# Score matmuls of a cross-attention kernel in tiles of 32 rows by 64 queries instead of 32 rows by 128 queries

## The diff under test

Each score matmul is cut in two: the first takes queries 0 to 63 of the block of 128, the second queries 64 to 127. Each writes 64 partitions of the same columns of the same bank. A unit has 64 score matmuls and as many weight loads in place of 32; each streams the same 77 keys. Nothing else differs.

```diff
                 for n in range(QT):
                     for j in range(HG):
                         rows = slice(DH * j, DH * j + DH)
-                        last = nc.tensor.matmul(ps[:, j, TOKENS * n:TOKENS * n + TOKENS], q[rows, c % 2, P * n:P * n + P],
-                                                k[rows, b, g, :], start=True, stop=True)
+                        for half in range(2):
+                            at = P // 2 * half
+                            last = nc.tensor.matmul(ps[at:at + P // 2, j, TOKENS * n:TOKENS * n + TOKENS],
+                                                    q[rows, c % 2, P * n + at:P * n + at + P // 2],
+                                                    k[rows, b, g, :], start=True, stop=True)
                 last.then_inc(scores_made, 1)
```

## The program it belongs to

```python
# B=2, S=2048, D=640, 20 heads of 32 channels, context (2, 77, 1024)
q = split_heads(x @ w_q, 20)
k = split_heads(text @ w_k, 20);    v = split_heads(text @ w_v, 20)      # 69 tokens
k_ip = split_heads(ip @ w_k_ip, 20); v_ip = split_heads(ip @ w_v_ip, 20)  # 8 tokens
def sdpa(q, k, v, mask=None):
    scores = einsum('bhqd,bhkd->bhqk', q, k) / sqrt(32)
    if mask is not None:
        scores = scores + mask
    return einsum('bhqk,bhkd->bhqd', softmax(scores), v)
out = merge_heads(sdpa(q, k, v)) + merge_heads(sdpa(q, k_ip, v_ip, mask_ip(bbox)))
out = out @ w_out + b_out + x
```

## Baseline

| | before |
|---|---|
| median of 3 runs | 450.94 us (450.47 to 451.38) |
| the profiled execution's own time | 448.92 us |
| its span in the profile | 446.9 us |
| PE busy | 428.7 us, 96% |
| PEld (weight loads) busy | 334.0 us, 75% |
| DVE busy | 352.0 us, 79% |
| ACT busy | 134.4 us, 30% |
| POOL busy | 156.9 us, 35% |
| mean granted TensorE clock | 0.996 of full speed |

### One profiled run, no edit

The page is one execution under the profiler, slowest core; times in us unless marked ns, Lnnn a source line. Parts: engine busy times, 40 slices in busy tenths (PEclk is TensorE's granted clock), DMA queues, the critical chain, the costliest instruction groups (busy, mean ns, idle before and its releaser), DMA issues.

```text
span 446.9 us, 14693 instructions
## 1 busy us (share of the span) xinstructions
PE 428.7 (96%) x6690; PEld 334.0 (75%) x6690; DVE 352.0 (79%) x466; ACT 134.4 (30%) x196; POOL 156.9 (35%) x129
## 2 busy tenths in 40 slices
PE   3789989989999999999999999999999999999997
PEld 3668878867777777777777777777777777777785
DVE  2385697789888898888888998898888988888712
ACT  3235534444323322243223323332224322222200
POOL 1164222368332642254233622255324522332200
PEclk9899999999999999999999999999999999999999
DMA  8969430014213312431114211331234111121333
GB/s 304 365 208 371 150 133 4 25 50 131 79 48 121 113 55 68 121 101 48 50 54 152 95 59 50 119 97 48 72 96 137 56 48 48 50 72 49 104 136 117
DMA packets 22381, 46.97 MB, mean 105 GB/s; under 512 B 2864, under 2 KB 2992, under 8 KB 22320
## 3 DMA queue, kind: packets, MB, share of 16 engines
q1 hardware_dynamic: 21744, 45.93, 30.3%
q10 hardware_dynamic: 576, 0.12, 0.1%
HBM read 35.55 MB, written 10.49 MB: 103 GB/s over the span
## 4 chain that ended last, share of the span: by engine, by line
PE 91%; DVE 4%; DMA 1%; ACT 1%; issue 1%; ACTq 0%
PE ps L580 64%; PE ps L629 13%; PE ps L611 9%; PE ps L657 3%; DMA bias<-in_b_out 1%; DVE scratch L524 1%; PE ps L663 1%; PE ps L701 1%; ACT vt L379 1%; DVE text_max L450 1%; DVE scratch L525 1%; DVE prob L456 1%; DVE scratch L522 0%; DVE den L474 0%; ACT prob L357 0%
## 5 line engine op out<-in xcount | busy, mean ns | idle before, releaser
L321 POOL TENSOR_TENSOR prob<-prob,rden 128x1104 f32<-128x1104 f32 x40 | 82.2, 2056 | 239.4 <-DVE rden L479 239.4
L580 PE MATMUL ps<-x_hi,wq_hi 128*128 128x512 f32 x200 | 85.1, 426 | 3.1 <-DVE x_lo L537 3.1
L353 ACT ACTIVATE q<-ps 128x512 f32<-128x512 f32 x40 | 23.9, 597 | 196.0 <-PE ps L580 196.0
L580 PE MATMUL ps<-o_hi,wo_hi 128*128 128x512 f32 x200 | 82.7, 413 | 0.0
L580 PE MATMUL ps<-o_hi,wo_lo 128*128 128x512 f32 x200 | 79.0, 395 | 0.0
L580 PE MATMUL ps<-o_lo,wo_hi 128*128 128x512 f32 x200 | 78.9, 395 | 0.0
L580 PE MATMUL ps<-x_lo,wq_hi 128*128 128x512 f32 x200 | 78.9, 394 | 0.0
L580 PE MATMUL ps<-x_hi,wq_lo 128*128 128x512 f32 x200 | 78.8, 394 | 0.0
L450 DVE TENSOR_REDUCE text_max<-ps 128x16 f32<-128x1104 f32 x40 | 52.2, 1304 | 25.0 <-PE ps L611 25.0
L486 DVE STREAM_TRANSPOSE prob_t<-prob 128x1536 f32<-128x1536 f32 x40 | 70.8, 1769 | 0.0
L474 DVE TENSOR_REDUCE den<-prob 128x16 f32<-128x1104 f32 x40 | 52.0, 1299 | 15.6 <-ACT prob L357 15.6
(11 more groups left out here) (50 smaller groups left out, 394.1 us busy)
## 6 DMA issues: line engine op xcount, KB each, us to landing
stage<-in_x SPq DMA_DIRECT2D x38, 256.0 KB, 3.1
res<-in_x SPq DMA_DIRECT2D x37, 256.0 KB, 2.7
out_tiles<-res SPq DMA_DIRECT2D x37, 256.0 KB, 2.1
wk_raw<-in_w_k SPq DMA_DIRECT2D x5, 512.0 KB, 6.5
wki_raw<-in_w_k_ip SPq DMA_DIRECT2D x5, 512.0 KB, 8.5
wv_raw<-in_w_v SPq DMA_DIRECT2D x5, 512.0 KB, 7.9
wvi_raw<-in_w_v_ip SPq DMA_DIRECT2D x5, 512.0 KB, 8.8
stage<-in_w_q SPq DMA_DIRECT2D x5, 320.0 KB, 9.8
```

Source lines behind the costliest of these rows:

```text
L321: nc.gpsimd.tensor_tensor(e[:, :, 0:TEXT], e[:, :, 0:TEXT], rden[:, par, 0, :].unsqueeze(2).to_broadcast([P, QT * HG, TEXT]), ALU.mult)
L353: nc.scalar.activation(q[:, c % 2, :], ps[:, Q_BANK, :], ACT.Copy, scale=SCALE).then_inc(q_copied, 1)
L580: return nc.tensor.matmul(ps[:, bank, :], w[:, g, P * kt:P * kt + P], m[:, b, kt, :], start=(n == 0), stop=(n == 3 * KD - 1))
```

## Expected

The prediction took TensorE to bound the kernel. To 450.9 us it added 1.6 us, a 2.0 us longer fill partly given back by shorter weight loads, making 452.5 us, with a range of 447.5 to 460.0 us.

## Timing with the edit

The kernel now needs 1.7% less time.

The changed kernel takes 443.72 us (median of 4 runs, 441.82 to 443.93) beside 450.71 us before (4 runs, 450.02 to 451.38). The ratio is 0.9832, with a 95% interval of 0.9806 to 0.9857: 1.7% faster. The prediction said 452.5 us, with 447.5 to 460.0 us as its range.

The account below looks back on a forecast made before the run.

Parts of the forecast that it names:

- TensorE bounds the kernel, and each unit's scores count in full: Whole kernel: TensorE makes up 91% of the chain, so nearly every nanosecond in a unit's scores counts 40 times.
- What limits the four wide tiles: Score matmuls: each place streams 77 keys eight times before and after; streams take 1.06 us a unit, issue not binding.
- A longer fill: Start of a unit's scores: last tile begins four pairs later, 0.05 us a unit, 2.0 us, kept as 1.6 us.
- The way to the other side: Scores: 128-column loads pace tiles, shorter ones interleave better; 1.06 to 0.95 us a unit, 446.5 us; chance of faster 0.28.
- The slow side: Scores: fixed cost per load in a row group shows at 64 pairs; 0.2 us a unit, 459 us; chance of slower 0.45.

## Afterwards

### Why the prediction was wrong

**TensorE bounds the kernel, and each unit's scores count in full: right.** A unit's hold, the time from its first score matmul to the next line's matmul, fell by 0.18 us (1.06 to 0.88). 39 times that is 7.0 us, and the span fell by 6.9 us, from 446.9 to 440.0. No wait of another engine took any of it.

**What limits the four wide tiles: wrong, and the step on which the sign hung.** The prediction argued that each place of the array streams 77 keys eight times before and after, took the 1.06 us as the time of those streams, and concluded that cutting the tiles could not shorten it. Eight streams of an estimated 63 ns are 0.5 us, half of that. The wide tiles were paced by their weight loads. TensorE executes a unit's scores before as 32 pairs of load and matmul, four side by side, and these rounds of four came 112 ns apart. With 39 of 77 keys streamed they stayed 112 ns apart, and the kernel took 449.31 us against 450.47 (ratio 0.9985, 0.9963 to 1.0007). With 96 of 128 query columns loaded and all keys streamed they came 85 ns apart, and the kernel took 441.98 us (ratio 0.9814).

**The main cause of the gain is that the two column halves of the array (queries 0 to 63 and 64 to 127 of a block) now load and stream side by side.** One block of 128 queries for four heads, with one of the two executed pairs of each matmul, took a round of four, 112 ns, set by its loads of 128 columns. In the changed kernel it takes a round of eight, and in the first half of a unit these come 67 ns apart. That is possible only because the loads of the two halves overlap in a row group: eight loads, two in each row group, start within 47 ns, while the next load of the same tile starts 55 ns after the first, so that two loads one after the other would take 110 ns. What sets the 67 ns is then the stream: with 39 of 77 keys in the same eight tiles the rounds came 58 ns apart, and the kernel took 439.77 us against 451.23 before (ratio 0.9767, 0.9733 to 0.9800).

Shorter loads alone give nothing. With the same 64-query tiles issued one half of the queries after the other, only four tiles were in use at first, each round of four took the same 67 ns, and the kernel took 450.26 us (ratio 0.9984, 0.9961 to 1.0006) with a hold of 1.08 us. The change is both, half the load and two columns of tiles at once, and the order of the loop decides whether it pays.

The trace of the kernel before held the number. A load of 128 columns took 187 ns and one of 32 took 102 ns, 0.89 ns a column; for 128 columns that is 113 ns, the measured round of 112. The loads of 96 and 64 columns, at 160 and 131 ns, lie on the same line. The duration itself is longer than what a load keeps from the next one, so 187 ns looked harmless in the busy share; the slope was what to read.

The Trainium skill has this cost on the page "TensorE: Matmul & The Clock Gate", section "LDWEIGHTS (loading the stationary operand)": columns divided by 1.2 ns, whatever the rows. By it 128 columns are an estimated 107 ns and 96 columns 80 ns; the measured rounds of 112 and 85 ns lie 5 ns above. The same page of the Trainium skill, section "The mechanism" in Part 3 on packing small matmuls, has loads overlapping running matmuls only where the row group differs. The measurement speaks against it. With the wide tiles the rounds stayed 112 ns apart when the stream was halved, so a load ran under the stream before it in its own row group, and with the halved tiles eight loads in four row groups started within 47 ns. The Trainium skill's page "TensorEngine Tiling (Array Packing)", section "Key Properties", says that different tiles can load and compute in parallel, and with that rule the trace agrees.

**A longer fill, 1.6 us in all: wrong in sign.** The eighth tile does start later than the fourth, at 49 in place of 22 ns. But the second round starts at 120 in place of 172 ns, since it waits for a shorter first load (with 96 columns it started at 145 ns), and from the last start to the next line's matmul pass 155 in place of 200 ns. The ends of a unit's scores gave time back.

**The way to the other side named the right cause at the wrong size.** The prediction's strongest way to a faster kernel was that 128-column loads pace the tiles; it priced it at 0.95 us a unit, 446.5 us, by the 14.8 ns a pair of the value products. Measured were 0.88 us, 13.8 ns a pair, and 443.72 us. The value products' 1.42 us for 96 pairs was read as the pace of any small tiles, but that pace is no constant: with sixteen tiles and 39 keys 128 pairs took 1.24 us, 9.7 ns a pair.

**The slow side, a cost that comes out with more pairs: there, but smaller than the gain at 64 pairs.** The prediction put 0.2 us a unit on a fixed cost per load that would show at 64 pairs. From the 33rd start to the last the changed kernel needs 408 ns; in rounds of eight 67 ns apart it would be 3 times 67 and 49, 250 ns. So by this estimate some 0.16 us a unit are lost there, and the gain is what is left. Sixteen tiles of 32 queries took 473.34 us, 1.49 us a unit in place of 0.88. Halving the keys there brought 1.49 to 1.24 us, so something that grows with the keys has a part; what paces the rest, and the last 32 pairs of the changed kernel, was not taken apart and stays open.

### What to carry to other kernels

When small tiles stand side by side, price a tile by the larger of its stream and its weight load, and take the load from the slope of load durations over columns (0.89 ns a column here) and not from the busy share. If the load is the larger (112 against about 63 ns here), cut the stationary side into column halves, and issue the halves next to each other; one half after the other gave nothing. The stream is then the next limit (rounds of 67 ns here). Stop before the number of pairs costs more than the loads save: here eight tiles gained 1.7%, and sixteen lost 5%.

### What was not expected of the hardware

- An f32 matmul of the source is executed as two pairs of load and matmul: 1280 records of each for 640 matmuls of the source. Weights are loaded twice and keys streamed twice, so counts of the source are half of what TensorE does.
- The first 32 pairs of such a group can start faster than those behind them. In the value products of the kernel before, the first 32 start within 235 ns and the other 64 need 899 ns more from the 33rd (321 to 1220 ns); in the changed kernel's scores it is 300 ns, and 408 ns for the other 32. With half of the keys the 408 became 378 ns, so the streams are not most of it. The Trainium skill's page "TensorE: Matmul & The Clock Gate", section "Architectural detail: the array is 16× 32×32, not 1× 128×128", gives TensorE a queue of 64 instructions, which is 32 pairs; that the queue running empty is the reason is a guess, and no run here varied it.
- Loads of 64 columns in the two column halves of one row group overlap: eight loads in four row groups start within 47 ns, and in the same tile the next load starts 55 ns after the first. With four tiles at a time, rounds of four take the same 67 ns as rounds of eight.
